# New queue orders in the front half of an eight-core gated attention and soft-MoE kernel

## The edit

The work is the same except for the warm-up products; the lists of all queues are put in a new order.

- DMA: W1 of group 0 goes ahead of the last three token tiles, W1 of group 1 and the gains ahead of the last two.
- TensorE: `product(1)` goes between `project(0, 1)` and `project(0, 2)`, `product(3)` between projections of tile 1; the projections of tiles 2 and 3 alternate. The eight 128-column warm-up products ahead of `product(0)` become one of 512 columns that waits for the first rounded context tile instead of for the kept x; two of 512 columns come at the very start, one between the two halves of the weight maxima, and three behind `product(0)`.
- ScalarE, VectorE, GpSimd: W1's parts are made earlier against the token tiles' steps; `keep_x` and `low_y` stand elsewhere; `x_quant(1)` follows `affine(0)` instead of preceding `centre(0)`.
- mu of group 1: `square_mu` and `high_mu` on ScalarE go ahead of the expert loop (before: in iterations 0 and 1), the low half on VectorE from iteration 2 to 1. For group 2, `high_mu` goes from iteration 6 to 5. `high_w1(3)` goes from iteration 3 to 1.
- Two constants go from immediates to a PSUM column, and `floor` to PSUM.

```diff
+        PROJECT_ORDER = [(0, 0), (0, 1), (0, 2), (1, 0), (1, 1), (1, 2), (2, 0), (3, 0), (2, 1), (3, 1), (2, 2), (3, 2)] + [(t, EARLY) for t in range(NT)]
         def nth_project(t, g):
-            return t * EARLY + g if g < EARLY else NT * EARLY + t
+            return PROJECT_ORDER.index((t, g))
...
-            for t in range(1, NT):
-                sp.dma_start(x_tile(t), x[t * P:(t + 1) * P, :]).then_inc(x_in[t], 16)
             load_w1(0)
+            sp.dma_start(x_tile(1), x[P:2 * P, :]).then_inc(x_in[1], 16)
             sp.dma_start(gam_bet[:, :, :].rearrange("p a d -> p (a d)"), gains.partition_broadcast(P)).then_inc(gains_in, 16)
             load_w1(1)
+            for t in range(2, NT):
+                sp.dma_start(x_tile(t), x[t * P:(t + 1) * P, :]).then_inc(x_in[t], 16)
             load_w1(2)
... GpSimd
             w_dequant(pool, nc.gpsimd, 0)
+            low_w1(pool, nc.gpsimd, 0, 0)
             w_dequant(pool, nc.gpsimd, 1)
-            low_w1(pool, nc.gpsimd, 0, 0)
             low_w1(pool, nc.gpsimd, 0, 1)
+            low_w1(pool, nc.gpsimd, 0, 2)
             root(0, 1, x_var_done, x_rstd_done)
-            low_w1(pool, nc.gpsimd, 0, 2)
             root(1, 0, var_done, rstd_done)
... ScalarE
+            high_w1(0, 0)
+            high_w1(0, 1)
             keep_x(0)
             bound(3)
-            high_w1(0, 0)
-            high_w1(0, 1)
...
             high_w1(1, 0)
             high_w1(1, 1)
+            high_w1(1, 2)
+            high_w1(1, 3)
             keep_u(0)
-            keep_own(0)
             scale_blocks(NT + 1)
             bound(NT + 1)
-            high_w1(1, 2)
-            high_w1(1, 3)
-            squares(0)
+            keep_own(0)
             centre_x(2)
...
+            for k in range(KD):
+                square_mu(1, k)
             split_y(2, 2)
+            for k in range(KD):
+                high_mu(1, k)
...
                 for k in range(KD):
-                    if i in (0, 4, 9):
+                    if i in (4, 9):
                         square_mu(i // G + 1, k)
-                    if i in (1, 6, 9):
+                    if i in (5, 9):
                         high_mu(i // G + 1, k)
-                    if i == 3:
+                    if i == 1:
                         high_w1(3, k)
... VectorE
             gated_stats(0)
-            x_quant(1)
             centre(0)
             affine(0)
+            x_quant(1)
+            low_u(0)
             x_stats(2)
-            low_u(0)
...
+                if i == 7:
+                    for k in range(KD // 2):
+                        low_mu(dve, nc.vector, 2, k)
...
-                if i in (2, 7, 10):
+                if i in (1, 10):
                     for k in range(KD // 2):
                         low_mu(dve, nc.vector, i // G + 1, k)
... TensorE
-            def warm_up(products):
+            def warm_up(spare, products):
                 for n in range(products):
-                    nc.tensor.matmul(X_TURN[:, 0:P], ones[:, :], ident[:, :], start=True, stop=True)
+                    nc.tensor.matmul(spare[:, :], ones[:, :], x_tile(0), start=True, stop=True)
...
             spread_scalars()
+            pe.wait_ge(x_in[0], 16)
+            warm_up(X_TURN, 2)
             turn_weight_amax(0)
             spread_weight_amax(0)
             turn_weight_amax(1)
+            warm_up(X_TURN, 1)
             spread_weight_amax(1)
             add_x()
             turn_x(0)
-            pe.wait_ge(x_kept, 1)
-            warm_up(8)
+            pe.wait_ge(q_rounded[0], 1)
+            warm_up(W_BOUND[0], 1)
             product(0)
+            warm_up(X_TURN, 3)
             turn_u(0)
             project(0, 0)
             project(0, 1)
             turn_x(1)
+            product(1)
+            turn_x(2)
             project(0, 2)
-            turn_x(2)
-            product(1)
             product(2)
             turn_u(1)
             turn_x(3)
+            project(1, 0)
+            project(1, 1)
             product(3)
-            project(1, 0)
             turn_u(2)
-            project(1, 1)
             project(1, 2)
             turn_u(3)
             project(2, 0)
+            project(3, 0)
+            mu_norms(0)
             project(2, 1)
-            mu_norms(0)
+            project(3, 1)
             spread_lengths()
             project(2, 2)
-            project(3, 0)
-            project(3, 1)
             project(3, 2)
```

More of the change, by code:

```diff
@@ L82, in flamingo_half @@
         rstd = sb("rstd", [P, 2, NT])
-        floor = sb("floor", [P, NT])
         amax = sb("amax", [P, NT, KD])
@@ L418, in _ @@
             split_w2(0)
+            for k in range(KD):
+                low_w1(pool, nc.gpsimd, 3, k)
             mu_root(1)
-            for k in range(KD // 2):
-                low_w1(pool, nc.gpsimd, 3, k)
+            split_w2(1)
             sum_squares(2)
             for k in range(KD // 2, KD):
-                low_w1(pool, nc.gpsimd, 3, k)
-            split_w2(1)
+                low_mu(pool, nc.gpsimd, 2, k)
             mu_root(2)
-            for k in range(KD // 2, KD):
-                low_mu(pool, nc.gpsimd, 2, k)
             for e in range(2, 6):
@@ L590, in _ @@
             high_w1(1, 1)
+            high_w1(1, 2)
+            high_w1(1, 3)
             keep_u(0)
-            keep_own(0)
             scale_blocks(NT + 1)
             bound(NT + 1)
-            high_w1(1, 2)
-            high_w1(1, 3)
-            squares(0)
+            keep_own(0)
             centre_x(2)
[L599 to L602, removed]
             high_w1(2, 0)
             high_w1(2, 1)
-            split_y(0, 1)
+            dequant_x(1)
+            split_y(0, 0)
+            scale_blocks(NT + 2)
             keep_x(1)
-            dequant_x(2)
-            centre_x(3)
+            bound(NT + 2)
             high_w1(2, 2)
             high_w1(2, 3)
+            centre_x(3)
+            split_y(0, 1)
+            dequant_x(2)
+            scale_blocks(NT + 3)
+            keep_x(2)
+            bound(NT + 3)
+            squares(0)
             split_y(0, 2)
-            scale_blocks(NT + 3)
-            bound(NT + 3)
-            keep_x(2)
+            keep_u(1)
+            dequant_x(3)
+            keep_own(1)
+            keep_x(3)
             square_mu(0, 0)
             high_mu(0, 0)
[L617 to L620, removed]
+            split_y(1, 0)
             square_mu(0, 1)
@@ L623, in _ @@
             squares(1)
+            split_y(1, 1)
             square_mu(0, 2)
+            keep_u(2)
             high_mu(0, 2)
-            keep_u(2)
-            split_y(1, 0)
             squares(2)
             square_mu(0, 3)
-            split_y(1, 1)
-            high_mu(0, 3)
             split_y(1, 2)
             keep_u(3)
+            high_mu(0, 3)
             squares(3)
             split_y(2, 0)
+            split_y(3, 0)
             split_y(2, 1)
+            split_y(3, 1)
+            keep_lengths()
+            for k in range(KD):
+                square_mu(1, k)
             split_y(2, 2)
-            keep_lengths()
-            split_y(3, 0)
-            split_y(3, 1)
+            for k in range(KD):
+                high_mu(1, k)
             split_y(3, 2)
@@ L703, in x_stats @@
                 dve.wait_ge(x_mean_done, t + 1)
-                nc.vector.tensor_scalar(s[:, 7:8], s[:, 7:8], 1.0, LN_EPS, ALU.mult, ALU.add).then_inc(x_var_done, 1)
+                nc.vector.scalar_tensor_tensor(s[:, 7:8], s[:, 7:8], 1.0, SMALL[:, 72:73], ALU.mult, ALU.add).then_inc(x_var_done, 1)
             def x_quant(t):
@@ L711, in x_quant @@
                 dve.wait_ge(x_rstd_done, t + 1)
-                link.then(nc.vector.tensor_scalar(floor[:, t:t + 1], stat[:, 0, t, 7:8], rstd[:, 0, t:t + 1], ACT_EPS, ALU.mult, ALU.mult))
-                link.then(nc.vector.tensor_scalar(small[:, KD:2 * KD], small[:, 0:KD], floor[:, t:t + 1], 1.0 / FP8_MAX, ALU.max, ALU.mult))
+                least = SMALL[:, 64 + t:65 + t]
+                link.then(nc.vector.tensor_scalar(least, stat[:, 0, t, 7:8], rstd[:, 0, t:t + 1], ACT_EPS, ALU.mult, ALU.mult))
+                link.then(nc.vector.tensor_scalar(small[:, KD:2 * KD], small[:, 0:KD], least, 1.0 / FP8_MAX, ALU.max, ALU.mult))
                 nc.vector.reciprocal(quant[:, NT + t, :], small[:, KD:2 * KD]).then_inc(x_quant_done, 1)
@@ L763, in gated_stats @@
                 link.then(nc.vector.bn_aggr(s[:, 6:8], s[:, 0:6]))
-                nc.vector.tensor_scalar(s[:, 7:8], s[:, 7:8], 1.0 + LN_EPS, LN_EPS * LN_EPS, ALU.mult, ALU.add).then_inc(var_done, 1)
+                nc.vector.scalar_tensor_tensor(s[:, 7:8], s[:, 7:8], 1.0 + LN_EPS, SMALL[:, 73:74], ALU.mult, ALU.add).then_inc(var_done, 1)
             def centre(t):
@@ L842, in low_z @@
                 nc.vector.tensor_tensor(z_lo[:, c % Z_SLOTS, :], z_bank(c), z_hi[:, c % Z_SLOTS, :].bitcast(F32), ALU.subtract).then_inc(z_lo_done, 1)
+            dve.wait_ge(tanh_done, 3)
```

(23 more changed lines are left out.)

## The program it belongs to

```python
x = x + tanh(g_xattn[0]) * xattn(layernorm(x), ctx_2048)
x = x + tanh(g_ffn[0]) * ffn(layernorm(x), ...)

# xattn: both operands rounded to fp8 and back (activations by 1x128 block, weights by 128x128 block)
return einsum('emk,enk->emn', quant_dequant(x), quant_dequant(weight))

# ffn: 512 tokens n, D = 512, 16 experts e, 128 slots s, hidden 128
x_ln = (x - mean) / sqrt(var + LN_EPS) * gamma + beta
logits = einsum('bnd,des->bnes', l2norm(x_ln) * scale, l2norm(mu, 0))
dispatch = softmax(logits, axis=1)                      # over the tokens
combine = softmax(logits.reshape(B, N, E * S), axis=-1)  # over all slots
slot_in = einsum('bnd,bnes->besd', x_ln, dispatch)
h = gelu(einsum('besd,edh->besh', slot_in, W1) + b1)
slot_out = einsum('besh,ehd->besd', h, W2) + b2
out = einsum('bsd,bns->bnd', slot_out.reshape(B, E * S, D), combine)
```

## Where the time went without the edit

| what | before |
|---|---|
| time, median of 3 runs | 216.42 us (215.4 to 224.57) |
| profiled execution, its own time | 215.56 us |
| its span, slowest core | 213.8 us (cores: 211.3 to 213.8) |
| granted TensorE clock, all cores | 0.952 of full speed |
| PE busy | 180.7 us, 85% |
| DVE, ACT, POOL busy | 127.4, 106.0, 97.8 us |
| PE busy in 0 to 28, 28 to 46, 46 to 89 us | 14.03, 9.20, 40.78 us |
| 100 to 115 us | PE busy 13.50 us, granted clock 0.89 |

### Profiler output for the unedited kernel

One profiled execution on the slowest core, in us unless ns is written; L12 is line 12 of the kernel. 1 busy time (PEld: TensorE's weight loads), 2 busy tenths in 40 slices (PEclk: granted clock), 3 DMA queues, 4 the chain that ended last, 5 costly groups with the idle time before them and its releaser, 6 DMA issues.

```text
span 213.8 us, 2616 instructions; the slowest of 8 cores (211.3 to 213.8 us)
## 1 busy us (share of the span) xinstructions
PE 180.7 (85%) x856; PEld 143.0 (67%) x856; DVE 127.4 (60%) x270; ACT 106.0 (50%) x221; POOL 97.8 (46%) x99
## 2 busy tenths in 40 slices
PE   1289449239979899999979999799999899999993
PEld 0158137137347687888868878588888688879782
DVE  2997457431874552325997967674529756669522
ACT  4579057923672341228637676133594423855320
POOL 2358354540243770102945878603288322333770
PEclk9999967856999999999979999999999999999999
DMA  5999920000000000191060005501020311120312
GB/s 153 282 258 338 356 92 2 0 0 3 0 0 0 0 0 3 23 323 46 2 236 13 0 0 195 174 30 49 0 52 0 98 49 52 49 49 0 100 52 98
DMA packets 5663, 16.98 MB, mean 79 GB/s; under 512 B 642, under 2 KB 642, under 8 KB 4626
## 3 DMA queue, kind: packets, MB, share of 16 engines
q1 hardware_dynamic: 5648, 16.81, 24.8%
q10 hardware_dynamic: 2, 0.00, 0.0%
HBM read 16.29 MB, written 0.52 MB: 79 GB/s over the span
## 4 chain that ended last, share of the span: by engine, by line
PE 58%; DVE 15%; ACT 15%; issue 6%; DMA 2%; POOL 1%; SPq 0%; ACTq 0%; DVEq 0%
PE bank_logits L965 20%; PE bank_acc L965 9%; PE bank_slots L965 7%; PE bank_slots L1007 4%; PE bank_z L1007 3%; ACT wts_hi L509 3%; DVE wts_lo L270 3%; PE bank_turn L965 3%; PE bank_slots L1102 2%; ACT mu_squares L524 2%; PE bank_turn L1087 2%; DMA mu_squares<-ctx_w 2%; PE bank_turn L1044 2%; DVE wts_hi L802 2%; PE bank_z L965 2%
## 5 line engine op out<-in xcount | busy, mean ns | idle before, releaser
L372 POOL TENSOR_SCALAR w_hi<-w_raw 128x512 fp32r<-128x512 f32 x16 | 10.7, 668 | 36.3 <-PE bank_acc L965 36.2
L965 PE MATMUL bank_logits<-uT_hi,wts_hi 128*128 128x512 f32 x56 | 23.3, 416 | 2.8 <-DVE wts_lo L270 2.8
L264 POOL TENSOR_TENSOR wts_lo<-wts_raw,wts_hi 128x512 fp32r<-128x512 f32 x16 | 20.7, 1315 | 8.7 <-ACT wts_hi L509 8.7
L965 PE MATMUL bank_logits<-uT_hi,wts_lo 128*128 128x512 f32 x56 | 22.4, 400 | 0.0
L965 PE MATMUL bank_logits<-uT_lo,wts_hi 128*128 128x512 f32 x56 | 22.4, 400 | 0.0
L374 POOL TENSOR_TENSOR w_lo<-w_raw,w_hi 128x512 fp32r<-128x512 f32 x16 | 21.1, 1317 | 1.3
L554 ACT ACTIVATE e_hi<-bank_turn 128x512 fp32r<-128x512 f32 x16 | 9.5, 591 | 22.6 <-PE bank_turn L1087 22.6
L965 PE MATMUL bank_logits<-wts_hi,uT_hi 128*128 128x512 f32 x24 | 11.9, 497 | 8.8 <-POOL wts_lo L264 7.3
L360 POOL TENSOR_TENSOR mu_squares<-mu_squares 128x1024 f32<-128x1024 f32 x4 | 9.6, 2396 | 19.5 <-ACT mu_squares L524 19.5
L509 ACT ACTIVATE wts_hi<-wts_raw 128x512 fp32r<-128x512 f32 x32 | 18.3, 617 | 0.0
L547 ACT ACTIVATE eT<-l_scaled,shift,logit_scale 128x512 f32<-128x512 f32 x16 | 13.0, 810 | 7.1 <-DVE l_scaled L747 7.0
(11 more groups left out here) (190 smaller groups left out, 499.6 us busy)
## 6 DMA issues: line engine op xcount, KB each, us to landing
wts_raw<-w SPq DMA_DIRECT2D x4, 1024.0 KB, 12.6
wts_raw<-mu SPq DMA_DIRECT2D x4, 1024.0 KB, 7.8
w_raw<-w SPq DMA_DIRECT2D x16, 256.0 KB, 2.7
mu_squares<-ctx_w SPq DMA_DIRECT2D x4, 256.0 KB, 5.3
b_bc<-b SPq DMA_DIRECT2D x4, 256.0 KB, 12.2
x_own<-x SPq DMA_DIRECT2D x2, 256.0 KB, 5.0
x_rest<-x SPq DMA_DIRECT2D x2, 256.0 KB, 6.8
gam_bet<-gains SPq DMA_DIRECT2D x1, 512.0 KB, 11.6
```

Of the source, the lines that this page charges most:

```text
L264: eng.tensor_tensor(wts_lo[:, place, cols], wts_raw[:, place, cols], wts_hi[:, place, cols].bitcast(F32), ALU.subtract).then_inc(w1_lo_don ...
L372: nc.gpsimd.tensor_scalar(w2_hi[:, e % W2_SLOTS, :], w2_raw[:, e % 2, :], 1.0, 1.0, ALU.mult, ALU.mult).then_inc(w2_hi_done, 1)
L965: ins = nc.tensor.matmul(dst, a, c, start=start and n == 0, stop=stop and n == len(passes) - 1, skip_group_check=not check)
```

## On the chip

The kernel now needs 6.9% less time.

| what | before | after |
|---|---|---|
| time, median | 216.15 us (4 runs, 215.40 to 224.57) | 200.92 us (4 runs, 200.65 to 201.37) |
| ratio after to before | | 0.931, 95% interval 0.927 to 0.934 |
| span of the slowest core | 213.8 us | 199.3 us |
| median of the eight cores' spans | 211.8 us | 198.4 us |
| granted clock, all cores | 0.952 | 0.972 to 1.000 |

The kernel is 7% faster. PE is busy for the same time as before, so the 14.5 us by which the span is shorter are 14.4 us of idle time. But the busy time isn't all the same work. The warm-up products fill 3.8 us before and 9.5 us after. Without them PE's work takes 176.9 us before and 171.1 us after, 5.8 us less, because less of it runs at the low clock; the rest of the span, pauses and warm-up products together, falls from 36.9 to 28.2 us, 8.7 us less.

What follows compares the result with a forecast made beforehand. TensorE was taken to bound the kernel, busy for 180.7 of 213.8 us. Gains of 4.5 + 5 + 3.7 + 2 = 15 us, less 2 us for tighter waits and mu work, gave about 203 us, range 197 to 212 us.

Steps and rivals of the forecast that it cites:

- Tile 0's product released early, and the quantizing of tile 1 off its chain: Ahead of turn_u(0): one warm-up product released earlier lets product(0) end near 20.3 us, x_quant(1) leaves the chain; 4 to 5 us.
- The gap ahead of the third projection of tile 0: Project(0, 2)'s 7.3 us wait for GpSimd's low parts of W1: product(1) fills it, high parts come earlier; 5 us.
- The clock behind that gap: Without the pause project(0, 2) runs at the high clock, 2.7 us saved, and 1 us of the similar loss in project(0, 0).
- Mu's group 1 ahead of the loop: Expert loop, 100 to 115 us: group 1 of mu prepared ahead gives back about 2 of 3 us of idle and clock loss.
- Friction: Tighter waits between product(t), VectorE's u and the next projection, and mu work before the loop on ScalarE; 2 us off.
- The way to the other side: In-order queues hold new waits, TensorE pauses elsewhere at the low clock: about 216 or 221 us; slower by over 2% 0.05.
- the middle portion: From turn_u(0) to product(2): the filled gap, 5 us, plus the clock in project(0, 2) and project(0, 0), 3.7 us.

## Looking back

### Why the prediction was right, and which terms were off

The main cause: TensorE's pauses, and the work at half clock behind them. Its idle time fell by 14.4 us (33.1 to 18.7 us) at the same busy time; with the warm-up products counted as idle, 8.7 us of the 14.5 us are pauses and 5.8 us are the same work done at a higher clock. The largest single portion lies ahead of the third projection of tile 0, which had waited 7.3 us for GpSimd's low parts of W1 and then run at half clock. In the new order the second tile's product runs in that gap, the low parts are ready at 37.8 instead of 46.0 us, and the projection takes 2.8 instead of 5.5 us. With that product put back behind the projection, and all else new, the kernel took 208.3 us (one run) against 200.9.

- **Tile 0's product released early, and the quantizing of tile 1 off its chain: 4 to 5 us forecast.** Right at its place, and made of two parts. Turning tile 0's u started 4.2 us earlier. With the old eight warm-up products back it started 2.6 us later and the kernel took 203.5 us, 2.6 us more; of the other 1.6 us the quantizing step of tile 1, about 1.5 us, is the likely cause, as the wait for u fell from 4.2 to 2.7 us. The slowest cores gained most here: the eight products took 3.8 us on three cores and 2.05 us on the other five. I had product(0) end at 20.3 us; it ended at 21.2 us, because the last factor came at 20.0 us instead of 19.0.
- **The gap ahead of the third projection of tile 0, filled by product(1), the second tile's product: 5 us forecast.** Right. The wait of 7.3 us became one of 0.7 us. The late product(1) brought back a wait of 4.3 us, and with that pause filled by spare products the kernel took 205.3 us, which is 4.3 us above the changed kernel. In the kernel before, moving only that product ahead of the projection, with all other lists old, shortened the undisturbed cores by only some 2 us, as ScalarE and GpSimd delivered no sooner. The gain needs both, the order of TensorE's list and the earlier deliveries. How much each of the earlier deliveries gives (the loads, ScalarE's high parts, GpSimd's list) wasn't tried, nor were the two constants by themselves; the steps on VectorE that read them took 0.15 us before and after.
- **The clock behind that gap: 2.7 us forecast, and 1 us in tile 0's first projection.** The first was right: filling the pause with spare products gave back 3.0 us (208.3, one run, to 205.3). The second was too large. From the start of the first projection to that of the second it took 4.1 us instead of 4.7, as 1.0 us went into a wait for W1's low parts. With no warm-up product at all the first projection took 4.67 us at the lower clock and the second started 2.0 us later, but the kernel took only 0.4 us longer, within the intervals: in the changed kernel its slowest core loses 1.6 us in a later projection (4.33 us), as four others do in theirs, and without the warm-up products none of the eight did.
- **The granted clock** was 0.69 between 28 and 46 us before and 1.00 between 24 and 42 us after on every core; a projection of 12 products took 2.76 us at the full 2.4 GHz, 0.23 us each, and 5.49 us at the low level, 1.2 GHz. The Trainium skill, page "TensorE: Matmul & The Clock Gate", section "What's actually happening", has the throttled state as the default that activity releases. The traces agree: these low stretches stand behind pauses, and the one behind the 4.3 us pause went when spare products filled it.
- **Mu's group 1 ahead of the loop: 2 us forecast.** This is the term that was mis-sized most for its size. With its preparation back in the loop (and W1's group 3 with it) the kernel took 204.2 us, 3.3 us more; first logits to end took 120.1 against 117.2 us. I had seen both losses in that stretch, 1.5 us of idle time and 1.6 us of clock, but took only two thirds of them as recoverable.
- **Friction, that is tighter waits between products, u and projections, and mu's squares ahead of the loop: 2 us taken off.** Somewhat too little. The new order was 14.1 us ahead when tile 2's product ended and 11.2 us ahead at the first logits, so 2.9 us were given back between: waits of 1.8 and 1.9 us for tile 3's dequantized x and for its u, and on the slowest core one projection of 4.33 us. The way to the other side that I had named, new pauses with the low clock behind them, is this one, at 2.9 us and not at 13 or more.

Portion by portion the traces gave 4.2, 9.9 and 3.3 us, less 2.9, where I had 4.5, 8.7 and 2, less 2. The forecast was 203 us and the result 200.9: the middle portion and the loop gave 1.2 and 1.3 us more, and the friction took back 0.9 us of that.

The parts undone one at a time cost 7.4, 2.6 and 3.3 us, together 13.3 of 15.0 us (215.9 less 200.9). The rest, about 1.7 us, would fit the 1.6 us ahead of turning tile 0's u that the old warm-up didn't take back. But the quantizing step wasn't undone by itself, and that the parts simply add up isn't shown.

### What to carry to other kernels

When an in-order engine waits on one item and later items of its list are ready, move one of those up; but check first when its own inputs come and what stands behind its output in the other lists, for alone it gave some 2 of the 7 us here. Count a pause of TensorE together with the half-speed work behind it, which cost 3.0 us beside a pause of 4.3. Weigh a warm-up product against what waits behind it: eight of them ahead of a ready product cost 2.6 us, seven longer ones, mostly in idle time, gave 0.4 us.

### What was not expected of the hardware

The same list of instructions got different clocks on different cores of one execution. In the kernel after, the stretch from 62 to 82 us, with PE busy all through it, shows a granted clock of 1.00 on cores 0, 2 and 7 and of about 0.91 on cores 1, 3, 4 and 6. Here are cores 0 and 1:

```profile
62.00:82.00 20.00, 20.00 (x93) 16.31 (x92) 7.56 (x13) 10.16 (x20) 12.24 (x15) 1.00 0.31 106
```

```profile
62.00:82.00 20.00, 20.00 (x86) 16.19 (x86) 7.05 (x12) 9.18 (x18) 10.72 (x13) 0.91 0.30 106
```

The pause ahead of it is 1.9 us on all of them. Core 5 shows 1.00 there too, but had its low stretch earlier, behind another pause of 1.9 us, and 0.91 from 42 to 62 us. The three cores without one have spans of 196.2 to 197.5 us, the five with one 198.2 to 199.3 us. Without any warm-up product the same pauses stood there, and none of the eight cores had such a stretch.

The eight old warm-up products show it too: 3.78 us on three cores and 2.05 us on five, in one execution and behind the same wait of 0.7 us; turning tile 0's u started at 28.09 us on core 6 and at 25.65 us on core 0. The metric takes the slowest core, so a pause can cost more than one core shows. With the second tile's product late the cores' spans in one execution ran from 201.8 to 206.5 us, the longest with a clock of 0.959, and the median core lost 4.1 us where the time lost 7.4; over the cores at the ordinary clock in all four executions the median loss was 6.8 us. What decides between the cores the runs do not show.
